# A windowed-attention and feed-forward kernel on eight cores: another order of the setup, and one normalised tile of four moved from VectorE to ScalarE

## Chip, cores and metric

The kernel runs on the 8 cores of one Trainium2 chip. Each core computes half of one of four images and needs nothing from the others. The metric is the time in microseconds of the slowest core; a value is the median over runs. "Setup" below is all that runs before the first band's border copies start.

## What is computed

Four images of 96 channels and 256x256 pixels go through one layer:

```
x = x + conv_and_attention(layernorm_over_channels(x))
t = tokens(x);  t = t + ffn(layernorm(t))
conv_and_attention(x):
    V = Wv x + bv;  Q, K = Wqk x + bqk
    attention in shifted 8x8 windows, 3 heads of 32, softmax(q k / sqrt(32) + bias + mask) v
    bias = relu(REL @ Wm1 + bm1) @ Wm2 + bm2        (relative positions, "position bias")
    conv = 5x5 depthwise convolution of V, reflected borders, + bdw
    return Wp (conv + attention) + bp
ffn: 96 -> 384 -> relu -> 96, inputs and weights rounded to 8 bits (5 exponent, 2 mantissa), sums to 16 bits
```

## The kernel before

A core works on its 128 image rows in four bands of 32. A band has 16 steps of eight windows each. While band b runs its attention steps, the steps also load, normalise and multiply by Wv what band b + 1 needs, the last band excepted. For the first band that work is the setup.

**x units.** The pixels that a band needs come as units of up to four tiles of 128 pixels x 96 channels (load_x, L313; 192 KB each): 22 for a plain band, 27 for the last ("wrap") band. The first five are border units, of which the fifth has a single tile; the others of a plain band all have four. A unit's path: VectorE takes statistics (measure, L766 to L775), GpSimd raises the variance to the power -0.5 (rstd, L954), the tiles are normalised into a ring of three (normalise, L781, on VectorE; normal, L638, on ScalarE, which needs minus mean times rstd from L788), TensorE turns them (L366), ScalarE stores them (store_x), TensorE multiplies by Wv (values, L374), ScalarE stores the values into v_own (store_values). In the setup VectorE and ScalarE take two tiles each of a whole unit, and the tiles of unit u are normalised in the middle of the measuring of unit u + 1 (finish, unit). In the steps VectorE takes all four.

**Setup, order by order.** The order on each engine is the program's, written out by hand. ScalarE issues the two convolution matrices (conv_own 4 x 1536 KB, conv_halo 4 x 768 KB) first, on its own DMA queue q10. SyncE, on queue q1, issues x unit 0, the identity, a row of ones for win, five small position inputs, x units 1 to 3, then wv, pick, masks, w1, w2, b2, b1, wqk, wva, wp, bdw, edges, and then the other x units, each after the unit four before it is normalised. wv, wqk, wva and wp have 97 rows (96 and a bias row). TensorE computes the hidden layer of the position bias (L394) and the near table (L400, L401) first, turns units 0 to 2, computes the bias by products with pick (L410), and then goes unit by unit. ScalarE applies the relu (L668) and stores near before its first unit. VectorE's constants (quantised weights and the bias table, L819 to L842) stand after unit 3. GpSimd clears all of v_own and two other buffers before its first power. TensorE needs the matrices only in the convolution, after the setup.

**The steps.** All engines run one loop over n (L441 scores on TensorE, L889 bias add on VectorE, L896 row maximum, L984 subtraction on GpSimd, L734 exp on ScalarE, L606 turn of the probabilities, L529 product with the values, L918 scaling, L991 conv add on GpSimd, L596 turn, L561 Wp product, L924 residual, then layer norm and ffn of earlier chunks, L939 and L943 among them). VectorE normalises the tiles of unit n - 1 between L924 and L939. ScalarE's order in a step is: copies of the turned probabilities, zt, stores of values, q and k, three ffn copies, ht, store_x, exp, two copies of v_s, and the copy of o16. SyncE issues the load of unit n + 2 at step n.

Of the kernel before, what the change touches and what calls it, by code (L numbers as in the profile page):

```python
# [5 lines left out]
ALU = mybir.AluOpType  # L6
# [23 lines left out]
UNIT = 4  # L30
# [13 lines left out]
LAG = 2  # L44
STEPS = UN + LAG + 4
# [3 lines left out]
def build(nc, xr, xw, wqk, wv, wva, wp, bdw, w1, b1, w2, b2, ident, own, halo, pick, rel, wm1, wm2, bm2, ones, masks,  # L49
          edges, out):  # L50
    ctx = ExitStack()
    with ctx:
# [186 lines left out]

        def measured(n, nxt):  # L240

            return n + 1 if nxt is not None else n - LAG

# [56 lines left out]
        def _(sp):  # L300
# [27 lines left out]
            sp.wait_ge(s_setup_done, 1)  # L328

            def body(band, wrap, nxt):  # L330
# [29 lines left out]
        def _(pe):  # L360
# [31 lines left out]
            pe.wait_ge(s_positions, 16 * 5)  # L392
            for k in range(2):
                mm(ps[:, k, 0:225], wm1_s[:, 128 * k:128 * k + 128], rel_s, start=True, stop=True).then_inc(s_hid, 1)  # L394
            for i in range(WS):
                o = ps[0:120, 2, 3 * i:3 * i + 3]
                for k in range(2):
                    if i == 0:
                        pe.wait_ge(s_hid_e, k + 1)
                    mm(o, hid[:, k, 15 * (7 - i):15 * (15 - i)], wm2_s[:, k, :], start=(k == 0), stop=False)  # L400
                last = mm(o, ones_s[:, 0:120], bm2_s, start=False, stop=True)  # L401
            last.then_inc(s_near, 1)
            pe.wait_ge(s_ident, 16)
            for u in range(3):
                first_turn(u)
            pe.wait_ge(s_near_e, 1)
# [766 lines left out]
```

## Time and profile before

| | |
|---|---|
| median of 3 runs | 994.83 us (994.0 to 997.38) |
| the profiled execution, its own time | 1001.02 us |
| its span, core 0 (slowest) | 999.2 us |
| spans of the other cores | 982.7 to 990.3 us |
| busy, core 0: PE, DVE, ACT, POOL | 82%, 69%, 60%, 59% |
| x load (192 KB), median from issue to landing | 2.5 us |
| conv_own, conv_halo loads, the same | 17.7 us, 29.5 us |

PE is TensorE, DVE VectorE, ACT ScalarE, POOL GpSimd, SP SyncE; a "q" behind one of them is its issuing side, and q1 and q10 are the DMA queues of SyncE and ScalarE. A row of a timeline merges instructions of one kind that follow each other: the time at which they start, their length together, their count behind the x, and in brackets the idle time of the engine before them with what ended it. Busy shares are means over stages with different limits; the kernel alternates between the setup, four convolutions and four loops of steps.

### The profile page before, as it was taken

The page shows a single profiled execution, that of the slowest core. Times are in us where ns is not written, and L with a number is a line of the kernel's source. Part 1 is how long each engine was busy: PE and PEld are TensorE (multiplying, and loading weights), DVE is VectorE, ACT ScalarE, POOL GpSimd, SP SyncE. Part 2 cuts the span into 40 slices and gives each one's busy share as a digit, 9 for nine tenths or more (in the row PEclk, how much of TensorE's full clock was granted, in tenths as well). Part 3 has the DMA queues.
Part 4 walks back from the last instruction along what each step waited for, and adds up shares of the span by engine and source line. Part 5 has one row for each costly group of instructions (what it writes and reads, how often), then busy time and mean ns, then how long its engine had stood idle before and what let it go on. Part 6 is the DMA issues. An engine that isn't in the chain of part 4 may idle for free. (4 is left out here: it accounts for less than half of the span.)

```text
span 999.2 us, 34774 instructions; the slowest of 8 cores (982.7 to 999.2 us)
## 1 busy us (share of the span) xinstructions
PE 823.3 (82%) x13965; PEld 635.9 (64%) x13965; DVE 691.1 (69%) x2417; ACT 594.7 (60%) x1220; POOL 586.0 (59%) x515
## 2 busy tenths in 40 slices
PE   0678888999976888999977988999977797789984
PEld 0566766677754766677755866677755585667762
DVE  0276168999975157999986167899977025478887
ACT  0158037889854046889864046889854103679984
POOL 4133025788885024788886025788887100479998
PEclk9999989999987879999996988999986687999996
DMA  9622611112112711122121611112113360001111
GB/s 270 190 80 65 137 50 42 51 57 73 59 63 64 118 49 50 34 73 68 55 65 57 134 53 41 45 62 74 54 61 95 53 113 23 18 18 53 54 50 55
DMA packets 45860, 70.63 MB, mean 71 GB/s; under 512 B 6976, under 2 KB 44552, under 8 KB 45184
## 3 DMA queue, kind: packets, MB, share of 16 engines
q1 hardware_dynamic: 39073, 51.82, 18.6%
q10 hardware_dynamic: 6624, 16.54, 6.3%
q8 instruction: 114, 1.87, 0.8%
q14 instruction: 49, 0.40, 0.1%
HBM read 41.55 MB, written 12.58 MB: 54 GB/s over the span
## 5 line engine op out<-in xcount | busy, mean ns | idle before, releaser
L616 ACT ACTIVATE kept<-ps 64x256 f32<-64x256 f32 (+3 forms) x384 | 188.0, 490 | 198.2 <-issue 117.9
L616 ACT ACTIVATE area<-ps 128x384 f32<-128x384 f32 (+4 forms) x449 | 221.1, 552 | 132.3 <-PE ps L606 50.6
L954 POOL TENSOR_TENSOR small<-small,power 128x4 f32<-128x4 f32 (+3 forms) x109 | 143.7, 1318 | 94.1 <-DVE small L775 91.3
L984 POOL TENSOR_TENSOR area<-area 128x768 f32<-128x768 f32 x64 | 94.1, 1470 | 89.7 <-DVE area L896 89.3
L781 DVE TENSOR_SCALAR area<-kept,meanvar,small 128x96 f32<-128x96 f32 x315 | 139.1, 496 | 0.3 <-issue 0.3
L860 DVE COPY v_own<-ps 128x476 f32<-128x476 f32 (+2 forms) x58 | 37.9, 657 | 135.3 <-PE ps L473 135.3
L374 PE MATMUL ps<-wv_s,win 97*64 97x96 f32 x1428 | 94.8, 282 | 32.9 <-ACT win L616 28.5
L939 DVE TENSOR_SCALAR area<-area,cols 128x512 f16<-128x512 f16 x192 | 111.6, 634 | 0.2
L1007 POOL CAST area<-area 128x1536 fp8e5<-128x1536 f16 x64 | 96.7, 1511 | 24.8 <-DVE area L939 24.7
L374 PEld LDWEIGHTS ps<-wv_s,win 97*64 97x64 f32 x1428 | 77.2, 159 | 52.2 <-issue 32.6
L889 DVE TENSOR_TENSOR area<-ps,table 128x384 f32<-128x384 f32 x144 | 66.1, 504 | 55.7 <-PE ps L441 53.4
L529 PEld LDWEIGHTS ps<-kept,area 128*64 128x64 f32 x1536 | 69.5, 145 | 43.1 <-issue 38.7
L766 DVE BATCH_NORM_STATS2 stats<-kept 128x6 f32<-128x96 f32 x357 | 65.3, 244 | 45.7 <-DMA kept<-in_xr 35.0
L529 PE MATMUL ps<-kept,area 128*64 128x66 f32 x1536 | 83.6, 238 | 10.4 <-ACT v_own L616 9.4
L429 PE MATMUL ps<-win,wqk_s 97*64 97x512 f32 x256 | 79.2, 696 | 11.0 <-issue 4.2
L975 POOL MEMSET area<- 1x512 f32 x4 | 2.1, 520 | 145.7 <-SPq L337 145.7
L991 POOL TENSOR_TENSOR area<-area,v_own 128x384 f32<-128x384 f32 x64 | 77.7, 1214 | 4.3 <-DVE area L918 4.1
L537 PE MATMUL ps<-area,w_s 96*128 96x512 f16 x192 | 75.5, 424 | 0.4 <-DVE area L889 0.4
L366 PE MATMUL ps<-ident_s,area 128*96 128x128 f32 x357 | 66.8, 318 | 8.7 <-ACT win L616 6.8
L473 PE MATMUL ps<-area,conv_halo 64*64 64x68 f32 (+1 forms) x1536 | 60.7, 231 | 15.4 <-DMA area<-v_own 15.3
L616 ACT ACTIVATE v_own<-ps 128x384 f32<-128x384 f32 (+3 forms) x120 | 55.7, 498 | 23.8 <-PE ps L374 23.8
L473 PEld LDWEIGHTS ps<-area,conv_halo 64*64 64x64 f32 x1536 | 54.1, 137 | 19.8 <-DMA area<-v_own 16.9
(73 smaller groups left out, 1587.8 us busy)
## 6 DMA issues: line engine op xcount, KB each, us to landing
kept<-in_xr SPq DMA_DIRECT2D x93, 192.0 KB, 2.5
area<-in_xw SPq DMA_DIRECT2D x64, 192.0 KB, 2.5
out<-area SPq DMA_DIRECT2D x64, 192.0 KB, 1.9
conv_own<-in_own ACTq DMA_DIRECT2D x4, 1536.0 KB, 17.7
area<-v_own SPq DMA_DIRECT2D x40, 102.0 KB
area<-v_own ACTq DMA_DIRECT2D x40, 102.0 KB
conv_halo<-in_halo ACTq DMA_DIRECT2D x4, 768.0 KB, 29.5
area<-v_own SPq DMA_DIRECT2D x60, 25.5 KB
```

The costliest lines, as they stand in the source:

```text
L374: last = mm(ps[64 * h:64 * h + 64, bank, C * t:C * t + C], normal_x(u, wrap)[:, t, 64 * h:64 * h + 64], wv_s[:], start=True, stop=True)
L429: q = mm(ps[64 * i:64 * i + 64, first, :], wqk_s[:, 64 * i:64 * i + 64], x, start=True, stop=True)
L473: last = mm(out_of(g, k, w), conv_halo[64 * w:64 * w + 64, c0 + k, :], view(area, NB * (c0 + k), 64, (ROW, rows), (1, NB), at=64 * w), sta ...
L529: last = mm(o, pt_s[:, 2 * h + a, 64 * b:64 * b + 64], v_s[back % 2][:, 2 * a + b, :, VH * h:VH * h + VH], start=True, stop=True)
L537: mm(ps[:, bank, :], w1_s[:, 128 * h:128 * h + 128], ht[c3 % 2], start=True, stop=True).then_inc(s_f1, 1)
L616: return nc.scalar.activation(o, i, ACT.Copy, scale=scale)
L781: return v.tensor_scalar(xn[u % XN_RING][:, t, 0:c], xin[u % XIN_RING][:, t, 0:c], meanvar[:, u % 3, 4 + t, 0:1], small[:, u % 3, 2, 4 + t ...
L939: last = v.tensor_scalar(y[:, j, :], y[:, j, :], cols[:, 9 + j:10 + j], 0.0, ALU.add, ALU.max)
L954: gp.tensor_tensor(small[:, k, 2, lo:hi], small[:, k, 1, lo:hi], power[:, lo:hi], ALU.pow).then_inc(s_rl, 1)
L984: gp.tensor_tensor(pp, pp, rowmax.unsqueeze(2).broadcast_to([128, 12, 64]), ALU.subtract).then_inc(s_sub, 1)
L991: gp.tensor_tensor(o_s, o_s, conv_tile(back), ALU.add).then_inc(s_oa, 1)
L1007: gp.tensor_copy(z8[c3 % 2], y16[c3 % 2], saturate=False).then_inc(s_z8, 1)
```

## The change

A constant says after which unit the position bias is computed (POSITIONS_AT = 7) and at which unit the matrices are issued (MATRICES_AT = 2). SyncE sends x unit 1 and wv earlier, units 2 and 3 ahead of the position inputs, and the other eleven small loads three at a time behind x units 4 to 7. ScalarE issues a pair of matrix loads behind each of units 2 to 5. TensorE computes the hidden layer behind unit 7, near behind unit 8 and the bias behind unit 10, in other PSUM banks; VectorE's constants stand behind unit 13. GpSimd clears only the pads and one column of v_own. In the steps ScalarE normalises the fourth tile of every whole x unit, between its v_s copies and its o16 copy; VectorE computes minus mean times rstd for that tile and normalises the other three; VectorE, TensorE and SyncE wait for s_xna as well.

```diff
+POSITIONS_AT, MATRICES_AT = 7, 2
+        def whole(u, wrap):
+            return unit_of(u, wrap)[2] == UNIT
+        def whole_until(u, wrap):
+            return sum(whole(k, wrap) for k in range(u + 1))
...
 SyncE, setup
             load_x(0, 0, False)
             sp.dma_start(ident_s[:], ident).then_inc(s_ident, 16)
+            load_x(0, 1, False)
             sp.dma_start(win[C:C + 1, :, :].rearrange("p b k -> p (b k)"), ones).then_inc(s_ones, 16)
+            sp.dma_start(wv_s[:], wv).then_inc(s_wv, 16)
+            for u in range(2, XIN_RING):
+                load_x(0, u, False)
             for dst, src in [(rel_s, rel), (wm1_s, wm1), (wm2_s, wm2), (bm2_s, bm2), (ones_s, ones[:, 0:128])]:
                 sp.dma_start(dst, src).then_inc(s_positions, 16)
-            for u in range(1, XIN_RING):
-                load_x(0, u, False)
-            loads = [(wv_s, wv), (pick_s, pick), (masks_s, masks), (w1_f, w1), (w2_f, w2), (b2_f, b2), (cols[:, 3:6], b1),
+            loads = [(pick_s, pick), (masks_s, masks), (w1_f, w1), (w2_f, w2), (b2_f, b2), (cols[:, 3:6], b1),
                      (wqk_s, wqk), (wva_s, wva), (wp_s, wp), (cols[0:C, 1:2], bdw), (cols[:, 12:16], edges)]
-            for n, (dst, src) in enumerate(loads):
-                sp.dma_start(dst if isinstance(dst, bass.AP) else dst[:], src).then_inc(s_wv if n == 0 else s_weights, 16)
             for u in range(XIN_RING, UNITS):
                 load_x(0, u, False)
+                for dst, src in loads[3 * (u - XIN_RING):3 * (u - XIN_RING) + 3]:
+                    sp.dma_start(dst if isinstance(dst, bass.AP) else dst[:], src).then_inc(s_weights, 16)
 SyncE, steps
                     if n >= 2 and in_range(n + XIN_RING - 2, nxt):
+                        sp.wait_ge(s_xna, whole_until(n - 2, nxt))
                         load_x(band + 1, n + XIN_RING - 2, True)
 TensorE, setup (positions, near and bias hold what stood in line before, in banks 3 and 4, 7, and 3)
-            for u in range(3):
-                first_turn(u)
...
+            first_turn(0)
+            first_turn(1)
             pe.wait_ge(s_wv, 16)
-            first_values(0)
-            for u in range(3, UNITS):
+            for u in range(2, UNITS):
                 first_turn(u)
                 first_values(u - 2)
+                if u == POSITIONS_AT:
+                    positions()
+                if u == POSITIONS_AT + 1:
+                    near()
+                if u == POSITIONS_AT + 3:
+                    bias()
 TensorE, steps
                         pe.wait_ge(s_xn, n - 1)
+                        pe.wait_ge(s_xna, whole_until(n - 2, nxt))
                         free(6)
                         turn(n - 2, 6, nxt)
 ScalarE, setup
-            for c in range(0, C, CHUNK):
-                act.dma_start(conv_own[:, c:c + CHUNK, :], own[:, c:c + CHUNK, :]).then_inc(s_mats, 16)
-            for c in range(0, C, CHUNK):
-                act.dma_start(conv_halo[:, c:c + CHUNK, :], halo[:, c:c + CHUNK, :]).then_inc(s_mats, 16)
-            for k in range(2):
-                act.wait_ge(s_hid, k + 1)
-                nc.scalar.activation(hid[:, k, :], ps[:, k, 0:225], ACT.Relu).then_inc(s_hid_e, 1)
-            act.wait_ge(s_near, 1)
-            copy(near_s, ps[0:120, 2, 0:24]).then_inc(s_near_e, 1)
...
                 if k >= 3:
                     store_values(k - 3, (k - 3) % 3)
+                if k == POSITIONS_AT:
+                    for part in range(2):
+                        act.wait_ge(s_hid, part + 1)
+                        nc.scalar.activation(hid[:, part, :], ps[:, 3 + part, 0:225], ACT.Relu).then_inc(s_hid_e, 1)
+                if k == POSITIONS_AT + 2:
+                    act.wait_ge(s_near, 1)
+                    copy(near_s, ps[0:120, 7, 0:24]).then_inc(s_near_e, 1)
+                if MATRICES_AT <= k < MATRICES_AT + C // CHUNK:
+                    c = CHUNK * (k - MATRICES_AT)
+                    act.dma_start(conv_own[:, c:c + CHUNK, :], own[:, c:c + CHUNK, :]).then_inc(s_mats, 16)
+                    act.dma_start(conv_halo[:, c:c + CHUNK, :], halo[:, c:c + CHUNK, :]).then_inc(s_mats, 16)
 ScalarE, steps (ahead of the o16 copy)
+                    if in_range(n - 1, nxt) and whole(n - 1, nxt):
+                        u = n - 1
+                        act.wait_ge(s_nm, whole_until(u, nxt))
+                        if u >= XN_RING:
+                            act.wait_ge(s_back, u + 1 - XN_RING)
+                        nc.scalar.activation(xn[u % XN_RING][:, 3, :], xin[u % XIN_RING][:, 3, :], ACT.Identity,
+                                             bias=small[:, u % 3, 0, 7:8], scale=small[:, u % 3, 2, 7:8]).then_inc(s_xna, 1)
 VectorE, setup
-                if u == 3:
+                if u == POSITIONS_AT + 6:
                     constants()
 VectorE, steps
                         if n >= 3:
                             dve.wait_ge(s_xn, n - 2)
+                            dve.wait_ge(s_xna, whole_until(n - 3, nxt))
...
                         dve.wait_ge(s_rl, measured(u, nxt))
+                        if whole(u, nxt):
+                            v.scalar_tensor_tensor(small[:, u % 3, 0, 7:8], meanvar[:, u % 3, 7:8, 0], -1.0,
+                                                   small[:, u % 3, 2, 7:8], ALU.mult, ALU.mult).then_inc(s_nm, 1)
...
-                        for t in range(unit_of(u, nxt)[2]):
+                        for t in range(3 if whole(u, nxt) else unit_of(u, nxt)[2]):
                             last = normalise(u, t)
 GpSimd
-            gp.memset(v_own[:], 0.0)
+            gp.memset(v_own[:, 0:PAD], 0.0)
+            gp.memset(view(v_own, PAD + ROW - 1, 128, (ROW, WROWS + 2)), 0.0)
+            gp.memset(v_own[:, PAD + (WROWS + 2) * ROW:], 0.0)
```

## Rows read from the trace of the kernel before

**Rows 1.** DMA view of 0 to 50 us (40 slices), then of 10 to 20 us (packets, MB, share).

```profile
DMA  0698999999899999898999999998589920000003
...
q10 hardware_dynamic: 276, 3.04, 93.7%
q1 hardware_dynamic: 276, 0.13, 5.8%
```

**Rows 2.** Timeline of SyncE's DMA issues in the setup: start, length, what.

```profile
6.11 29.42 SPq L325 DMA_DIRECT2D area<-in_pick  x1
...
39.19 3.28 SPq L325 DMA_DIRECT2D wva_s<-in_wva  x1
42.52 3.39 SPq L325 DMA_DIRECT2D wp_s<-in_wp  x1
```

**Rows 3.** Timeline of VectorE in the setup.

```profile
30.73 0.74 DVE L766 BATCH_NORM_STATS2 stats<-kept 128x6 f32<-128x96 f32 x4 [17.54 <-DMA kept<-in_xr]
...
51.12 0.23 DVE L819 CAST identh_s<-ident_s 128x128 f16<-128x128 f32 x1 [7.47 <-DMA cols<-in_edges]
...
56.27 0.26 DVE L766 BATCH_NORM_STATS2 stats<-kept 128x6 f32<-128x96 f32 x1 [0.21 <-DVE table L842]
...
60.51 0.73 DVE L766 BATCH_NORM_STATS2 stats<-kept 128x6 f32<-128x96 f32 x4
```

**Rows 4.** Timeline of ScalarE and its DMA issues in the setup.

```profile
0.74 2.50 ACTq L663 DMA_DIRECT2D conv_own<-in_own  x4
3.27 2.77 ACTq L665 DMA_DIRECT2D conv_halo<-in_halo  x4
...
40.88 0.19 ACT L616 ACTIVATE area<-ps 120x24 f32<-120x24 f32 x1 [10.80 <-PE ps L401]
...
99.35 0.74 ACTq L287 DMA_DIRECT2D area<-v_own  x1
```

**Rows 5.** Timeline of TensorE in the setup.

```profile
27.82 1.86 PE L394 MATMUL ps<-area 3*128 3x225 f32 x4 [27.82 <-DMA area<-in_ones]
29.61 1.08 PE L400 MATMUL ps<-area 128*120 128x3 f32 x4
...
51.23 2.86 PE L410 MATMUL ps<-area 120*64 120x24 f32 x29 [5.59 <-DMA cols<-in_edges]
...
77.92 1.09 PE L366 MATMUL ps<-ident_s,area 128*96 128x128 f32 x4
...
95.25 0.61 PE L366 MATMUL ps<-ident_s,area 128*96 128x128 f32 x4 [0.33 <-ACT win L616]
```

**Rows 6.** Timeline of VectorE in the first band's steady steps.

```profile
194.98 1.07 DVE L889 TENSOR_TENSOR area<-ps,table 128x384 f32<-128x384 f32 x3
...
200.31 1.91 DVE L781 TENSOR_SCALAR area<-kept,meanvar,small 128x96 f32<-128x96 f32 x4
...
204.45 1.01 DVE L889 TENSOR_TENSOR area<-ps,table 128x384 f32<-128x384 f32 x2
...
270.55 1.07 DVE L889 TENSOR_TENSOR area<-ps,table 128x384 f32<-128x384 f32 x3
```

**Rows 7.** Timelines of GpSimd, TensorE and ScalarE in the same steps.

```profile
200.89 1.27 POOL L991 TENSOR_TENSOR area<-area,v_own 128x384 f32<-128x384 f32 x1
...
193.85 0.80 PE L441 MATMUL ps<-kept 32*64 32x64 f32 x48
203.44 0.80 PE L441 MATMUL ps<-kept 32*64 32x64 f32 x48
...
203.28 0.87 ACT L616 ACTIVATE area<-ps 128x384 f32<-128x384 f32 x2 [0.73 <-PE ps L606]
```

**Rows 8.** Groups by line and form, 0 to 110 us: count, busy us and mean ns, idle.

```profile
L781 DVE TENSOR_SCALAR area<-kept,meanvar,small 128x96 f32<-128x96 f32 x42 | 13.3, 324 | 0.0
L788 DVE SCALAR_TENSOR_TENSOR small<-meanvar,small 128x4 f32<-128x4 f32 x22 | 2.9, 132 | 1.0 <-POOL small L954 0.9
L638 ACT ACTIVATE area<-kept,small 128x96 f32<-128x96 f32 x42 | 16.9, 457 | 13.0 <-DVE small L788 13.0
```

More of the change, by code:

```diff
@@ L390, in first_values @@
                 values(u, u % 3)
-            pe.wait_ge(s_positions, 16 * 5)
-            for k in range(2):
-                mm(ps[:, k, 0:225], wm1_s[:, 128 * k:128 * k + 128], rel_s, start=True, stop=True).then_inc(s_hid, 1)
-            for i in range(WS):
-                o = ps[0:120, 2, 3 * i:3 * i + 3]
-                for k in range(2):
[L398 to L401, printed above, removed]
@@ L402, in _, with positions @@
-            last.then_inc(s_near, 1)
-            pe.wait_ge(s_ident, 16)
-            for u in range(3):
-                first_turn(u)
-            pe.wait_ge(s_near_e, 1)
-            pe.wait_ge(s_weights, 16 * 11)
-            for half in range(2):
-                for j in range(WS):
-                    last = mm(ps[64 * half:64 * half + 64, 3, 24 * j:24 * j + 24], pick_s[:, half, j, :], near_s,
-                              start=True, stop=True)
-            last.then_inc(s_bias, 1)
+            def positions():
+                pe.wait_ge(s_positions, 16 * 5)
+                for k in range(2):
+                    mm(ps[:, 3 + k, 0:225], wm1_s[:, 128 * k:128 * k + 128], rel_s, start=True, stop=True).then_inc(s_hid, 1)
@@ new lines, in near, with bias @@
+            def near():
+                for i in range(WS):
+                    o = ps[0:120, 7, 3 * i:3 * i + 3]
+                    for k in range(2):
+                        if i == 0:
+                            pe.wait_ge(s_hid_e, k + 1)
+                        mm(o, hid[:, k, 15 * (7 - i):15 * (15 - i)], wm2_s[:, k, :], start=(k == 0), stop=False)
+                    last = mm(o, ones_s[:, 0:120], bm2_s, start=False, stop=True)
+                last.then_inc(s_near, 1)
+            def bias():
+                pe.wait_ge(s_near_e, 1)
+                pe.wait_ge(s_weights, 16 * 11)
+                for half in range(2):
+                    for j in range(WS):
+                        last = mm(ps[64 * half:64 * half + 64, 3, 24 * j:24 * j + 24], pick_s[:, half, j, :], near_s,
+                                  start=True, stop=True)
+                last.then_inc(s_bias, 1)
@@ L660, in store_values @@
                 last.then_inc(s_ve, 1)
-            for c in range(0, C, CHUNK):
-                act.dma_start(conv_own[:, c:c + CHUNK, :], own[:, c:c + CHUNK, :]).then_inc(s_mats, 16)
-            for c in range(0, C, CHUNK):
-                act.dma_start(conv_halo[:, c:c + CHUNK, :], halo[:, c:c + CHUNK, :]).then_inc(s_mats, 16)
-            for k in range(2):
-                act.wait_ge(s_hid, k + 1)
-                nc.scalar.activation(hid[:, k, :], ps[:, k, 0:225], ACT.Relu).then_inc(s_hid_e, 1)
-            act.wait_ge(s_near, 1)
-            copy(near_s, ps[0:120, 2, 0:24]).then_inc(s_near_e, 1)
             act.wait_ge(s_ones, 16)
```

## The prediction

> **What bounds the kernel now.** I read three stretches of the slowest core, core 0, each with the view that shows who waits for whom: the setup (first to 99.35 us, where the first band's border copies start), the steady attention steps, and their tail. The page's chain of waits covers only the last 15 us, so the stretches are followed.
>
> In the setup ScalarE issues both convolution matrices before anything else, 9.4 MB on its own queue q10, and until they have come the x units stand still. The counts to look at are those of 10 to 20 us: both queues moved 276 packets, but q10's carried 3.04 MB and q1's 0.13 MB [rows 1]. Work is shared packet by packet, and a matrix packet is a whole 12 KB row. In the 40 slices of 0 to 50 us the DMA engines are full until 40 us [rows 1], with the matrices until about 36 us. SyncE meets the same thing: its load of pick waits 29.42 us, to 35.5 us, for a place in its queue, and wva and wp wait 3.28 and 3.39 us with no matrix left [rows 2]. Those two have 97 rows, and I read these waits as one DMA ring taking 97 packets in a row, about 0.034 us each. VectorE waits 17.54 us for x unit 1, idles until the constants start at about 51 us, and measures unit 4 at 56.27 us and unit 7 at 60.51 us [rows 3]. TensorE computes the position bias inside this wait: hidden layer 1.86 us, near table from 29.61 us until ScalarE takes it at 40.88 us, pick product 2.86 us [rows 4, 5]. So those 16 us are nearly free today. From unit 5 on TensorE and ScalarE pace the units: a turn costs 1.09 us up to that of unit 11 at 77.92 us and 0.61 us from there to that of unit 21 at 95.25 us [rows 5], 1.73 us a unit. The granted-clock column says 1.00 for both, so I go by the lengths, which differ by nearly the two levels, 1.2 and 2.4 GHz.
>
> In the steady steps (the seventh to fifteenth of each of the three bands that prepare a next one, 27 in all) VectorE doesn't idle before the next bias add: its row at 204.45 us has no idle time [rows 6]. One step is 204.45 - 194.98 = 9.47 us, and (270.55 - 194.98) / 8 = 9.45 us on average. But the scores it adds to ended at 203.44 + 0.80 = 204.24 us [rows 7], 0.21 us earlier; a step before, the lead is 194.98 - 194.65 = 0.33 us. Behind VectorE stands a second ring of waits: statistics, GpSimd's power and conv add (until 202.16 us), the turn of the attended values, the turn of the probabilities, the scores [rows 7]. It takes about 9.2 us.
>
> **The change, part by part.**
>
> *Memsets, order of the small loads.* GpSimd clears two pads and a column in place of 9,862 columns, and x units 0 to 3 and wv go before the matrices. These remove the first 27 us of waiting, but what counts is when unit 7 can be measured.
>
> *The matrices move behind units 2 to 5.* ScalarE now issues eight loads, about 5.3 us of its time [rows 4], in four pairs. The first pair goes out after the third unit's normalisation and the first store: with x loads that land in 2.5 us (page, table above), units 4 to 7 measured 1.4 us apart [rows 3] and the one-ring load of wv ahead, I put that at 15 us. The transfer took 35 us beside a nearly empty q1, so it ends near 48 us (bounds 45 and 51). SyncE issues x unit 6 and then wqk, wva and wp on the same condition, so all of it lands in the contended time. Each of 16 rings carries 64 matrix rows, and so lets through 64 packets of q1: 8 of unit 6 and 56 of wqk. The remaining 41 and the 194 of wva and wp follow at 0.034 us, 8 us [rows 2]. Unit 7, queued behind wp, lands at 55 us (bounds 50 and 58) against a measurement at 60.51 us today. The gain that is left of 27 us is some 5.5 us. The Trainium skill (DMA: Bandwidth & Descriptors, Why a DMA increments its semaphore by 16 and not by 1) says that a copy uses the largest number of rings up to 16 that divides its outer dimension; 97 is then one ring, and the trace agrees (3.28 us for 37.5 KB, against 2.5 us for 192 KB). The same page (Queues, rings and completion order) has a ring keep its turn for some 9 to 17 descriptors; the matched packet counts don't decide it, and wqk would then end 2 us earlier.
>
> *Positions, near, bias move into the loop.* They stand in TensorE's order between units, so their time is paid by all units behind. The hidden layer holds TensorE 1.86 us and ScalarE some 4 us. The near table is 24 tiny products with their weight loads, 40.88 - 29.61 = 11.3 us at the slow length; at the fast one half, 6 us. The bias is 32 products, 3.2 us or 1.7 us. Walking the units from 55 us at today's slow pace: unit 8 turned at 66, near 69 to 80, units 9 and 10 turned and the bias done at 88.5 us, or 85 us if TensorE is fast from 80 us. Only then comes the turn of unit 11, today at 77.92 us: 7 to 10.6 us late, whereas unit 8 was still early. The rest keeps today's pace. VectorE's constants (5.1 us, from 51.12 us to 56.27 us [rows 3]) go after unit 13; VectorE is then three units ahead, which covers them. Setup: **+8 us**, bounds +2 (TensorE fast before near, and near 6 us) and +12.
>
> *A tile of an x unit goes to ScalarE.* VectorE loses one of four 128x96 tensor-scalars, which take 1.91 us together in a step, 0.48 us each, against 0.32 us in the setup (the bounds; I take the first, which stands where the edit does); it gains one instruction that takes 132 ns over 4 columns, here with 1 [rows 6, 8]. It is 0.35 us shorter, but can use only the lead of the scores, 0.33 and 0.21 us, less some 0.04 us for the signal, mean 0.23 us, before it waits for them. 27 x 0.23 = **-6.2 us**. ScalarE gains one 128x96 activation, 0.46 us by its mean in the setup [rows 8], placed before the o16 copy; it idles 0.73 us ahead of the next probabilities [rows 7], which covers it. If that cover is gone, the probabilities' copy and what follows are late. The last unit of each of three bands, whose tiles nothing covers before its turn, gives 0.3 us: **-0.8 us**. Steps outside these wait for the scores already: nothing.
>
> *New waits.* VectorE, TensorE and SyncE wait on s_xna one step or more after ScalarE's tile; behind SyncE's stand loads needed two steps later. Nothing, bounds 0 and +1 us. The eight loads hold back ScalarE in the setup only while it waits anyway.
>
> The sum against the profiled execution: 1001.02 us (span 999.2 and 1.8 around it) + 8 - 7 = 1002 us. That run is 6.2 us over the median of 994.83 us, so the same change on the median gives 996 us.
>
> **The rivals.**
>
> *A, the forecast:* longer setup, shorter steps, 996 us, own range 990 to 1002. For it: equal packet counts and the spare 0.2 us. Chance 0.5.
>
> *B, the loads pass the matrices.* If wqk, wva and wp are through before the first matrix row (they need 291 x 0.034 = 10 us alone), x unit 7 comes during the transfer, near 30 us, and near and positions hide as today. Then eight loads of q1 pass by 48 us, unit 9 is measured 15 us earlier than today, bias and constants cost 5 back: setup -7 to -10, total 979 to 983 us. Against it: the same semaphores release both. Chance 0.15.
>
> *C, fast TensorE from the start.* The length of a turn fell only at the twelfth unit; if near finds it fast, setup is +2 and the total 990 us. Against it: today near itself and the units after it ran slow. Chance 0.17.
>
> *D, slower: ScalarE becomes the bound of the steps.* Its place is between exp and the probabilities' copy. It has 0.73 us there [rows 7]; the tile takes 0.46, and the shorter step another 0.23. From a cost of 0.73 us for the tile with its waits on, all the gain is lost, and from 0.5 us some, and with setup +8 to +12 the total is 1003 to 1007 us. Against it: the tile's inputs are ready when ScalarE comes to it. Chance 0.18.
>
> **How the numbers follow.** The measurement tells about 0.3% (3 us) from no change. Faster by more: all of B, most of C (0.12), 0.05 of A: 0.32. Within: 0.27 of A, 0.05 of C: 0.32. Slower: 0.18 of A and D: 0.36. The range 982 to 1007 us leaves out the low half of B and little more.
>
> **What would show it.** Step by step: the first matrix issue near 15 us; unit 7 measured near 55 us and idle time ahead of it given to a DMA; wqk, wva, wp issues that wait long; a wait of ScalarE of about 9 us for the near products; the border copies start near 107 us in place of 99.35; steps of 9.2 us with VectorE waiting for the scores. Wrong would be: x units that flow between 16 and 48 us, near at the short length, or steps still 9.44 us.

## The result, and the profile after

The kernel after takes **1009.81 us** (median of 4 runs, 1005.36 to 1012.51) against 994.41 us for the kernel before (median of 4, 992.9 to 997.38). The ratio is **1.0147, 95% interval 1.0099 to 1.0195**: slower, and outside the range of 982 to 1007 us. Some executions of every kernel here are longer at a lower clock on the cores of one half of the chip; the ratios leave them out, the medians keep them. The profiled execution took 1012.51 us with a span of 1010.7 us, on core 4; the cores' spans go from 989.1 to 1010.7 us. The head of its page, and the row of VectorE's 512-column tensor-scalars:

```profile
span 1010.7 us, 34911 instructions; the slowest of 8 cores (989.1 to 1010.7 us)
...
PEclk9555897999997797999987889999987687979996
...
L979 DVE TENSOR_SCALAR area<-area,cols 128x512 f16<-128x512 f16 x192 | 120.7, 681 | 0.3 <-ACT area L643 0.2
```

The second to fourth slices, from 25 to 100 us, were granted 0.5 of TensorE's full speed.

The setup first, on core 0, as in the rows of before. Timeline of SyncE's issues and VectorE's statistics (start, length; in brackets the idle time ahead and what ended it); [rows 2, 3] hold the same of before:

```profile
15.35 0.29 SPq L338 DMA_DIRECT2D wqk_s<-in_wqk  x1
15.68 24.78 SPq L338 DMA_DIRECT2D wva_s<-in_wva  x1
40.50 9.05 SPq L338 DMA_DIRECT2D wp_s<-in_wp  x1
49.65 2.30 SPq L322 DMA_DIRECT2D kept<-in_xr  x1
```

```profile
31.60 0.74 DVE L802 BATCH_NORM_STATS2 stats<-kept 128x6 f32<-128x96 f32 x4 [13.46 <-DMA kept<-in_xr]
55.02 0.74 DVE L802 BATCH_NORM_STATS2 stats<-kept 128x6 f32<-128x96 f32 x4 [21.67 <-DMA kept<-in_xr]
```

Wqk, wva and wp have 97 rows. The issue of wqk takes 0.29 us; those of wva and wp behind it take 24.78 and 9.05 us, beside the matrices, and x unit 7 stands behind them. It is measured at 55.02 us. ScalarE (compare [rows 4]):

```profile
13.43 0.43 ACTq L707 DMA_DIRECT2D conv_own<-in_own  x1
...
79.07 0.19 ACT L643 ACTIVATE area<-ps 120x24 f32<-120x24 f32 x1 [10.49 <-PE ps L418]
```

And TensorE, core 0 (compare [rows 5]; L378 is the turn of a unit, L408 the hidden layer, L417 and L418 near, L427 the bias):

```profile
61.86 1.86 PE L408 MATMUL ps<-area 3*128 3x225 f32 x4
65.45 1.06 PE L378 MATMUL ps<-ident_s,area 128*96 128x128 f32 x4 [1.73 <-ACT win L643]
...
67.92 0.96 PE L417 MATMUL ps<-area 128*120 128x3 f32 x4
...
78.47 0.56 PE L418 MATMUL ps<-area 1*120 1x3 f32 x2
...
83.82 3.15 PE L427 MATMUL ps<-area 120*64 120x24 f32 x32
86.90 1.09 PE L378 MATMUL ps<-ident_s,area 128*96 128x128 f32 x4
...
106.90 1.09 PE L378 MATMUL ps<-ident_s,area 128*96 128x128 f32 x4
```

Unit 8 turns at 65.45 us, near holds TensorE from 67.92 to 79.03 us, unit 11 turns at 86.90 us. That is the forecast walk. What follows is not: the turns of units 12 to 20 come 2.50 us apart at the long length, where before unit 11 was the last long one and the units behind it took 1.73 us [rows 5]. The granted clock shows it on core 4, the slowest. This is its table of stretches (busy time of each engine, then the granted clock, the DMA share and GB/s), and below it its turns:

```profile
80.00:90.00 10.00, 10.00 (x92) 8.50 (x91) 5.54 (x35) 4.34 (x12) 1.17 (x1) 0.50 0.22 61
90.00:100.00 10.00, 10.00 (x82) 7.59 (x81) 8.79 (x67) 6.96 (x18) 5.13 (x5) 0.50 0.24 66
100.00:105.00 5.00, 4.38 (x60) 3.17 (x59) 3.63 (x27) 4.93 (x14) 2.06 (x3) 0.94 0.21 68
```

```profile
97.16 1.09 PE L378 MATMUL ps<-ident_s,area 128*96 128x128 f32 x4
99.66 1.06 PE L378 MATMUL ps<-ident_s,area 128*96 128x128 f32 x4
101.67 0.61 PE L378 MATMUL ps<-ident_s,area 128*96 128x128 f32 x4
103.43 0.61 PE L378 MATMUL ps<-ident_s,area 128*96 128x128 f32 x4 [0.34 <-ACT win L643]
```

At 0.50 (1.2 GHz) a turn takes 1.06 to 1.09 us and TensorE has no idle time; in the stretch that reads 0.94 it takes 0.61 us from 101.67 us on, at 2.4 GHz, and then waits for ScalarE. So on this core the lengths tell the level, and on core 3, whose column reads 0.50 until 100 us, they do too. On the other six, core 0 among them, the column says 1.00 with the same two lengths, and so it does on all eight in the profile before.

The long turns account for the whole of what follows unit 11. The cores of after had 2 to 10 of them from unit 11 on; core 2 with two took 22.1 us from there to the border copies, core 0 with ten 28.6 us. A straight line through the eight cores gives 20.95 us and 0.78 us for each long turn, against 20.9 to 21.4 us before. VectorE's constants, which now stand behind unit 13, leave nothing over.

Now the steady steps. On every core a step takes 9.35 us against 9.45 us before: 0.10 us gained, not 0.23. VectorE still has no idle time before the bias add. Timeline of VectorE on core 5, one step (L817 the three tiles, L979 the 512-column tensor-scalars):

```profile
225.55 1.72 DVE L817 TENSOR_SCALAR area<-kept,meanvar,small 128x96 f32<-128x96 f32 x3
227.20 2.12 DVE L979 TENSOR_SCALAR area<-area,cols 128x512 f16<-128x512 f16 x3
...
229.50 1.01 DVE L925 TENSOR_TENSOR area<-ps,table 128x384 f32<-128x384 f32 x2
```

GpSimd on the same core (L994 power, L1033 conv add, L1037 minus the mean, L1043 times the scale):

```profile
224.40 1.65 POOL L994 TENSOR_TENSOR small<-small,power 128x8 f32<-128x8 f32 x1 [0.53 <-DVE small L811]
226.02 1.19 POOL L1033 TENSOR_TENSOR area<-area,v_own 128x384 f32<-128x384 f32 x1
227.16 0.83 POOL L1037 TENSOR_TENSOR area<-area,meanvar 128x384 f32<-128x384 f32 x1
228.07 0.83 POOL L1043 TENSOR_TENSOR kept<-area,small 128x384 fp8e5<-128x384 f32 x1
```

Three tiles take 1.72 us where four took 1.91 [rows 6], though one takes 0.32 us in the setup [rows 8]. The same stretch, instruction by instruction, from the third tile to the last tensor-scalar:

```profile
226.03 1.25 DVE L817 TENSOR_SCALAR area<-kept,meanvar,small 128x96 f32<-128x96 f32 x1
227.20 0.95 DVE L979 TENSOR_SCALAR area<-area,cols 128x512 f16<-128x512 f16 x1
228.07 0.98 DVE L979 TENSOR_SCALAR area<-area,cols 128x512 f16<-128x512 f16 x1
228.97 0.34 DVE L979 TENSOR_SCALAR area<-area,cols 128x512 f16<-128x512 f16 x1
```

The first two tiles took 0.32 us each, while GpSimd ran its power. The third goes on until 227.28 us, 0.07 us after the end of the conv add. The first two tensor-scalars end at 228.15 and 229.05 us, 0.15 us after the ends of L1037 and L1043; the last, with no GpSimd instruction beside it, takes 0.34 us. Over seven steady steps on this core, 21 of the 42 tensor-scalars and tiles took 0.32 to 0.34 us, and each of the other 21 ended 0.06 to 0.15 us after a GpSimd instruction did. Over the whole kernel the mean of L979 is 681 ns.

So the last tensor-scalar ends at 229.32 us, 0.42 us after GpSimd's L1043 (228.90 us). The kernel before has the same distance. Its VectorE on core 5, in two steps running, and its GpSimd in the first of them:

```profile
224.70 2.57 DVE L781 TENSOR_SCALAR area<-kept,meanvar,small 128x96 f32<-128x96 f32 x4
227.19 1.44 DVE L939 TENSOR_SCALAR area<-area,cols 128x512 f16<-128x512 f16 x3
...
234.16 1.91 DVE L781 TENSOR_SCALAR area<-kept,meanvar,small 128x96 f32<-128x96 f32 x4
235.99 2.11 DVE L939 TENSOR_SCALAR area<-area,cols 128x512 f16<-128x512 f16 x3
```

```profile
227.28 0.93 POOL L1001 TENSOR_TENSOR kept<-area,small 128x384 fp8e5<-128x384 f32 x1
```

228.63 - 228.21 = 0.42 us again. Read line by line, L781 varies from 1.91 to 2.57 us and L939 from 1.44 to 2.11 us, but together they take 3.93 and 3.94 us. That is the mark of a wait that lies inside instructions: the records show it as busy time, not as idle time. The four tiles in 1.91 us were three of 0.32 to 0.33 us and one of 1.20 us.

### The profile page after: what moved, and what is told of

Same layout as the page of the kernel before. It is cut to its first block and busy times, and to the rows that moved or that the text cites. A ratio compares the mean times of both kernels' runs of the same rounds, so it can differ in the third digit from the quotient of the medians.

```text
span 1010.7 us, 34911 instructions; the slowest of 8 cores (989.1 to 1010.7 us)
## 1 busy us (share of the span) xinstructions
PE 828.2 (82%) x13965; PEld 641.6 (63%) x13965; DVE 684.3 (68%) x2417; ACT 625.0 (62%) x1287; POOL 574.6 (57%) x517
## 5 line engine op out<-in xcount | busy, mean ns | idle before, releaser
L994 POOL TENSOR_TENSOR small<-small,power 128x4 f32<-128x4 f32 (+3 forms) x109 | 144.3, 1323 | 114.9 <-DVE small L811 112.3
L386 PE MATMUL ps<-wv_s,win 97*64 97x96 f32 x1428 | 97.3, 288 | 32.9 <-ACT win L643 29.1
L979 DVE TENSOR_SCALAR area<-area,cols 128x512 f16<-128x512 f16 x192 | 120.7, 681 | 0.3 <-ACT area L643 0.2
L378 PE MATMUL ps<-ident_s,area 128*96 128x128 f32 x357 | 68.2, 322 | 51.3 <-ACT win L643 38.6
L817 DVE TENSOR_SCALAR area<-kept,meanvar,small 128x96 f32<-128x96 f32 (+1 forms) x248 | 110.0, 489 | 0.1
L455 PE MATMUL ps<-win,wqk_s 97*64 97x512 f32 x256 | 77.0, 677 | 8.9 <-ACT area L643 2.5
L378 PEld LDWEIGHTS ps<-ident_s,area 128*96 128x96 f32 x357 | 43.4, 147 | 60.5 <-DVE area L817 38.7
L1033 POOL TENSOR_TENSOR area<-area,v_own 128x384 f32<-128x384 f32 x64 | 76.4, 1194 | 6.3 <-DVE area L955 6.3
```

The source lines that it names most:

```text
L378: last = tp(ps[0:C, bank, 128 * t:128 * t + 128], xn[u % XN_RING][:, t, :], ident_s[:])
L386: last = mm(ps[64 * h:64 * h + 64, bank, C * t:C * t + C], normal_x(u, wrap)[:, t, 64 * h:64 * h + 64], wv_s[:], start=True, stop=True)
L455: q = mm(ps[64 * i:64 * i + 64, first, :], wqk_s[:, 64 * i:64 * i + 64], x, start=True, stop=True)
L817: return v.tensor_scalar(xn[u % XN_RING][:, t, 0:c], xin[u % XIN_RING][:, t, 0:c], meanvar[:, u % 3, 4 + t, 0:1], small[:, u % 3, 2, 4 + t ...
L979: last = v.tensor_scalar(y[:, j, :], y[:, j, :], cols[:, 9 + j:10 + j], 0.0, ALU.add, ALU.max)
L994: gp.tensor_tensor(small[:, k, 2, lo:hi], small[:, k, 1, lo:hi], power[:, lo:hi], ALU.pow).then_inc(s_rl, 1)
```

## The experiments

Twelve experiments; ten of them are in this table, e9 and e12 further down. Means over the eight cores of the profiled execution, in us, of what the setup did; the last two columns are the median and the ratio to the kernel before on the same chip. "Long turns" counts those of unit 11 and later at the long length; the border copies end the setup.

| kernel | unit 7 measured | unit 11 turned | from there to border copies | long turns | border copies | median | ratio, 95% interval |
|---|---|---|---|---|---|---|---|
| before | 60.1 | 76.4 | 21.0 | 0.1 | 97.4 | 994.4 | 1 |
| after | 54.5 | 86.3 | 24.8 | 5.0 | 111.2 | 1009.8 | 1.0147 [1.0099, 1.0195] |
| e1_steps_only | 59.9 | 75.9 | 20.9 | 0 | 96.8 | 994.1 | 1.0013 [0.9978, 1.0048] |
| e2_setup_only | 53.8 | 84.9 | 24.8 | 4.6 | 109.8 | 1008.5 | 1.0128 [1.0067, 1.0188] |
| e3_near_early | 54.6 | 71.0 | 24.1 | 3.4 | 95.0 | 991.8 | 0.9969 [0.9931, 1.0007] |
| e6_busy_wait | 53.7 | 69.4 | 24.6 | 4.2 | 94.0 | 991.2 | 0.9932 [0.9908, 0.9956] |
| e4_split97 | 42.7 | 75.2 | 24.6 | 3.6 | 99.8 | 999.1 | 1.0045 [1.0016, 1.0075] |
| e5_split_near3 | 43.4 | 63.5 | 24.4 | 3.5 | 88.0 | 983.0 | 0.9855 [0.9807, 0.9902] |
| e8_before_split | 54.7 | 71.3 | 21.2 | 0.4 | 92.5 | 987.9 | 0.9944 [0.9898, 0.9991] |
| e7_matrices8 | 20.6 | 49.8 | 44.0 | 9.5 | 93.8 | 992.4 | 0.9961 [0.9928, 0.9994] |
| e10_matrices4 | 20.9 | 57.2 | 28.2 | 5.8 | 85.4 | 985.0 | 0.9853 [0.9812, 0.9895] |
| e11_matrices4_old_steps | 20.7 | 57.2 | 28.8 | 6.6 | 86.0 | 984.1 | 0.9852 [0.9821, 0.9882] |

**Which half of the change costs.** e1 is the kernel before with the steps of after; e2 is the kernel before with the setup of after.

```diff
 e1, on the kernel before
-                        for t in range(unit_of(u, nxt)[2]):
+                        for t in range(3 if whole(u, nxt) else unit_of(u, nxt)[2]):
...
 e2, on the kernel before
+POSITIONS_AT, MATRICES_AT = 7, 2
...
```

> The kernel before with the steps' part alone (ScalarE normalises the fourth tile). Theory S, by the changed kernel's trace: VectorE's three tiles take 1.72 us where four took 1.91 us, since one of them waits for the end of GpSimd's conv add, so a steady step falls only from 9.44 to 9.34 us: 27 x 0.1 = 3 us less, ratio 0.997, setup as before (97 us on the median core). Rival, the forecast's sum: 9.2 us a step, 6 to 7 us less, ratio 0.993. Rival, ScalarE as the bound: no gain or a loss, ratio 1.000 to 1.003.

> The kernel before with the setup's part alone. Theory: the whole loss is here, the border copies start at 106 to 116 us in place of 95 to 99 (mean +14 us), and the total is 14 to 18 us longer, ratio 1.014 to 1.018. Rival: part of the loss comes from the steps (the new waits), then this one is under 1.010.

The setup alone costs 1.3% and brings the border copies 12.4 us later; the steps alone, with the steady step at 9.35 us, can't be told from no change in the total. In the trace the steps of the three bands that prepare a next one take 3.0 us less than before from first to last bias add, summed and in the mean of the cores, in e1 as in after. So the loss is the setup's, and the gain of the steps is less than half of what was forecast.

**What in the setup.** e3 computes the hidden layer behind unit 4 and near behind unit 5, in the wait for the loads; bias, constants and matrices stay. e6 has them behind units 3 and 4, and adds 80 products of the identity with itself behind near, which nothing reads.

```diff
 e3
-POSITIONS_AT, MATRICES_AT = 7, 2
+POSITIONS_AT, MATRICES_AT = 4, 2
-                if u == POSITIONS_AT + 3:
+                if u == 10:
...
-                if u == POSITIONS_AT + 6:
+                if u == 13:
 e6, with POSITIONS_AT = 3
                     near()
+                    for _ in range(80):
+                        tp(ps[:, 4, 0:128], ident_s[:], ident_s[:])
```

> The changed kernel with the hidden layer behind unit 4 and the near table behind unit 5, both inside the wait for unit 7's load (near from 36 to 48 us, nothing else to do for TensorE), bias and constants where they were. Theory N, the near table in the unit loop costs its 11.2 us and the hidden layer 3 to 4 us, and puts off the moment from which TensorE's turns take 0.61 us: the border copies start 14 to 20 us earlier, at 92 to 98 us, and the total is 14 to 20 us under the changed kernel, ratio to before 0.995 to 1.001. Rival: the later load of unit 7 costs it, then this gains under 5 us and the ratio stays over 1.010.

> The changed kernel with the hidden layer behind unit 3 and near behind unit 4, and then 80 products of the identity with itself (128x128, into a bank that nobody reads) that fill TensorE's wait from 33 to about 54 us. They add work that the reference doesn't have and change no output. Theory G, TensorE's turns are slow because it did too little before them: its turns take 0.61 us from unit 6 on instead of from 76 to 87 us, ten units save up to 0.8 us each, and the border copies start at 86 to 91 us against 95 us with the early near table alone; ratio 0.986 to 0.993. Rival: the small 20-column or idle stretches don't matter and the length falls at some time of its own (near 78 us as before): border copies at 95 us or later.

In e3 x unit 7 comes at the same time as in after (54.6 and 54.5 us) and unit 11 turns 15.3 us earlier: near's 11.1 us and some 3.6 us of the hidden layer with its relus, which now lie in the wait. That is the exposed work, measured. Yet 24.1 us follow unit 11, not 21.0: long turns stay.

e6 asks whether TensorE can be kept fast over the wait. Its timeline of TensorE on core 1, and the stretches:

```profile
37.22 10.38 PE L443 MATMUL ps<-ident_s 128*128 128x128 f32 x80
47.44 0.60 PE L378 MATMUL ps<-ident_s,area 128*96 128x128 f32 x4
...
56.11 1.06 PE L378 MATMUL ps<-ident_s,area 128*96 128x128 f32 x4 [7.26 <-ACT win L645]
```

```profile
48.00:56.00 8.00, 0.85 (x17) 0.66 (x16) 2.22 (x16) 1.02 (x4) 0.66 (x1) 0.87 0.35 89
56.00:64.00 8.00, 7.47 (x52) 5.38 (x52) 7.63 (x57) 6.12 (x17) 4.82 (x6) 0.50 0.34 101
64.00:74.00 10.00, 8.16 (x129) 6.73 (x128) 8.64 (x57) 7.65 (x20) 3.66 (x4) 1.00 0.29 81
```

The added products ran at the short length (0.13 us each) and so did the turn behind them, 0.60 us. Then came 7.26 us without work, and the next turn was long again, at a clock of 0.50 until 64 us. The forecast of short turns from unit 6 on missed: 4.2 turns from unit 11 on were long, and the filler bought nothing measurable over e3. The level that the filler ran at did not survive the gap.

**The loads of 97 rows.** e4 is the kernel after with wv, wqk, wva and wp each loaded as 96 rows and 1 row; e5 also has near in the wait; e8 is the kernel before with the split alone.

```diff
-            sp.dma_start(wv_s[:], wv).then_inc(s_wv, 16)
+            sp.dma_start(wv_s[0:C, :], wv[0:C, :]).then_inc(s_wv, 16)
+            sp.dma_start(wv_s[C:C + 1, :], wv[C:C + 1, :]).then_inc(s_wv, 16)
...
-                    sp.dma_start(dst if isinstance(dst, bass.AP) else dst[:], src).then_inc(s_weights, 16)
+                    if dst is wqk_s or dst is wva_s or dst is wp_s:
+                        sp.dma_start(dst[0:C, :], src[0:C, :]).then_inc(s_weights, 16)
+                        sp.dma_start(dst[C:C + 1, :], src[C:C + 1, :]).then_inc(s_weights, 16)
...
 e5 also
-POSITIONS_AT, MATRICES_AT = 7, 2
+POSITIONS_AT, MATRICES_AT = 3, 2
```

> The changed kernel with each 97-row load (wv, wqk, wva, wp) split into 96 rows and 1. Theory R, one ring takes 97 packets in a row and each packet waits for a matrix packet: with 6 packets a ring in place of 97 the loads pass, SyncE's wait of 24.8 us for wva goes, unit 7 is measured near 30 us instead of 55, unit 8 near 40 us, units flow at one per 3 to 5 us until the matrices are in near 46 us, near is hidden in part, and the border copies start 10 to 25 us earlier than in the changed kernel. Rival, the matrices hold back the x units as such: unit 7 comes at 45 us or later and the gain is under 5 us.

> The changed kernel with the 97-row loads split into 96 rows and 1 and with the hidden layer behind unit 3 and near behind unit 4, so both repairs together. Theory: they are two costs of their own. Near runs from 22 to 33 us, where TensorE waits for unit 6; unit 7 is measured at 42 us, and the border copies start 10 us earlier than with the early near table alone (95 us), at 82 to 88 us; ratio to before 0.984 to 0.990. Rival: behind 42 us the x units wait for the matrices anyway (every one of their loads shares packet by packet), then units 8 and 9 come near 55 us and the gain over the early near table alone is under 4 us.

> The kernel before with its four 97-row loads split into 96 rows and 1. Theory R: the drain of wv, wqk, wva, wp on one ring (about 9 us from 39 to 48 us) goes, edges land near 43 us instead of 51 us, VectorE's constants start 7 to 9 us earlier, and the border copies start at 88 to 91 us instead of 97 us: ratio 0.990 to 0.994. Rival: these loads run beside something else that ends as late, then no change.

SyncE's issues in e4, core 0:

```profile
15.95 0.31 SPq L340 DMA_DIRECT2D wva_s<-in_wva  x1
...
16.63 0.31 SPq L340 DMA_DIRECT2D wp_s<-in_wp  x1
...
17.37 0.35 SPq L322 DMA_DIRECT2D kept<-in_xr  x1
```

Two issues of 24.78 and 9.05 us have become 0.31 us each, beside the same matrices, and unit 7 is issued at 17.37 us in place of 49.65. It is measured only 11.8 us earlier, at 42.7 us, where the forecast had it near 30: its own load landed after 25 us, at 42.5 us on core 0. So the loads of 97 rows held back what stood behind them, and the matrices hold back the x loads as well; that half of the rival is true. In the kernel before the split gives 5.4 us at unit 7 and 5.1 at unit 11. The two repairs nearly add: near in the wait took the border copies 16.2 us back, the split 11.4, and both together, e5, 23.2 us; the kernel is then 1.45% under the one before.

**The matrices later.** e7 issues them behind units 8 to 11, e10 behind units 4 to 7 (near's copy two units later), e11 is e10 with the steps of before.

```diff
 e7, on e5
-POSITIONS_AT, MATRICES_AT = 3, 2
+POSITIONS_AT, MATRICES_AT = 3, 8
 e10, on e5
+POSITIONS_AT, MATRICES_AT = 3, 4
-                if k == POSITIONS_AT + 2:
+                if k == POSITIONS_AT + 4:
```

> As the kernel with both repairs, with the matrices issued behind units 8 to 11 instead of 2 to 5. Theory R: the small loads and units 4 to 10 pass before a matrix row is in the queues, unit 7 is measured near 25 us, near hides behind nothing but takes 11 us, units 11 and up are slowed to one per 4 to 5 us for about 33 us (their loads give one packet for one of 12 KB or 6 KB), and the border copies start at 75 to 85 us, ratio 0.975 to 0.990. Rival: the x loads starve in the same way a few units later, and the setup ends where that of the kernel with both repairs does (within 3 us).

> The kernel with both repairs (97-row loads split, hidden layer behind unit 3 and near behind unit 4), with the matrices behind units 4 to 7 instead of 2 to 5 and ScalarE's copy of near two units later. Theory R: the six small loads that shared the contended time (48 of 64 packets a ring) are through before the matrices, so in the same 31 us the x units 7 to 14 pass, one per 4 us, near is hidden beside them, and the border copies start at 76 to 84 us against 88 us with both repairs; ratio to before 0.975 to 0.983. Rival: the x loads starve as with the matrices behind unit 8 (93.8 us) or the slow turns set the pace, then 88 us or later, ratio 0.985 or more.

> The same setup with the steps of the kernel before (VectorE all four tiles). Theory S: the steps' part is worth 0.1 us in each of 27 steady steps and loses some 1 us in the tail of the third band, so this one is 0 to 3 us slower than the one above, ratio 0.000 to 0.003 higher, with steady steps of 9.45 us. Rival: ScalarE's tile costs as much as it gains, the two ratios agree within 0.001.

Without the matrices in the way unit 7 is measured at 20.6 us and unit 11 turns at 49.8 us. The transfer then meets the later units: 44.0 us follow unit 11, and the border copies start at 93.8 us, not at the 75 to 85 forecast. In e10 unit 7 is as early (20.9 us), the border copies start at 85.4 us (forecast 76 to 84), and the total is that of e5. Three places of the matrices give 88.0, 85.4 and 93.8 us: the 9.4 MB can be moved about in the setup, but x units or TensorE wait for them somewhere. e11 against e10 says again that the new steps are worth nothing that can be measured in the total (984.1 and 985.0 us); in the trace the same three loops take 1.7 us less.

**What sets the step.** e9 is the kernel after, and leaves out the third tile of each whole unit in the steps. e12 makes GpSimd's subtraction of the mean over one column of 96, so that for the others it is left out, and the scaling behind it reads the tile without it; VectorE's work is untouched.

```diff
 e9
-                        for t in range(3 if whole(u, nxt) else unit_of(u, nxt)[2]):
+                        for t in range(2 if whole(u, nxt) else unit_of(u, nxt)[2]):
 e12
-                        gp.tensor_tensor(tc, t_ring[c1 % T_RING], meanvar[:, n % 3, 0:4, 0:1].broadcast_to([128, 4, C]),
+                        gp.tensor_tensor(tc[:, :, 0:1], t_ring[c1 % T_RING][:, :, 0:1], meanvar[:, n % 3, 0:4, 0:1],
...
-                        gp.tensor_tensor(h8[c1 % 2], tc, small[:, n % 3, 2, 0:4].unsqueeze(2).broadcast_to([128, 4, C]),
+                        gp.tensor_tensor(h8[c1 % 2], t_ring[c1 % T_RING], small[:, n % 3, 2, 0:4].unsqueeze(2).broadcast_to([128, 4, C]),
```

> The changed kernel with VectorE normalising two tiles of a whole x unit in the steps instead of three; the third is left out (so the values of later bands are wrong there), ScalarE does the fourth as before. Theory L: a VectorE tensor-scalar that meets a running GpSimd instruction waits for that instruction's end, so VectorE's stretch between the residual add and the row of relus is set by the end of GpSimd's conv add (1.19 us) and not by the number of tiles: two tiles and three relus together take nearly what three tiles and three relus took (3.8 us), and the steady step stays at 9.30 to 9.35 us. Rival, the sum of the work as forecast: 0.32 us less on VectorE, the step falls to about 9.17 us, where the scores end it.

> The kernel after, with GpSimd's subtraction of the mean in the steps made over one column in place of 96 (what it leaves out: the subtraction for the other 95 columns; the multiplication by the scale behind it reads the uncentred tile). VectorE's work is untouched. Theory G (the step is a ring VectorE, GpSimd, VectorE: statistics end, then GpSimd's power 1.65, conv add 1.19, subtraction 0.83 and scaling 0.83 us run without a gap, and VectorE's last tensor-scalar of 512 columns ends some 0.3 us after the last of them, because a tensor-scalar that meets a running GpSimd instruction goes on only when that has ended; then 4.4 us of VectorE to the next statistics: 9.35 us in all): the ring loses up to 0.7 us, the three tiles and the three 512-column tensor-scalars of VectorE get shorter although nothing of them changed, and the step falls until the scores bound it, to 9.15 to 9.20 us with idle time of VectorE before the bias add; total some 4 to 6 us under the kernel after (1009.8), 1003 to 1006. Rival V (VectorE's instructions simply are as long as they are, and the step is the sum of them): the step stays 9.35 us, the tensor-scalars keep 1.72 and 2.12 us, total 1009 to 1012. Setup end stays near 110 us in both.

VectorE in e9, core 5 (L817 with two tiles, two steps running):

```profile
219.98 1.56 DVE L817 TENSOR_SCALAR area<-kept,meanvar,small 128x96 f32<-128x96 f32 x2
221.46 2.11 DVE L979 TENSOR_SCALAR area<-area,cols 128x512 f16<-128x512 f16 x3
...
229.18 0.56 DVE L817 TENSOR_SCALAR area<-kept,meanvar,small 128x96 f32<-128x96 f32 x2
229.66 3.04 DVE L979 TENSOR_SCALAR area<-area,cols 128x512 f16<-128x512 f16 x3
```

VectorE in e12, core 5:

```profile
218.99 1.79 DVE L817 TENSOR_SCALAR area<-kept,meanvar,small 128x96 f32<-128x96 f32 x3
220.70 1.51 DVE L979 TENSOR_SCALAR area<-area,cols 128x512 f16<-128x512 f16 x3
...
222.61 1.02 DVE L925 TENSOR_TENSOR area<-ps,table 128x384 f32<-128x384 f32 x2
```

| kernel | tiles on VectorE | tiles and tensor-scalars together, us | steady step, us |
|---|---|---|---|
| before | 4 | 3.93, 3.94 | 9.45 |
| after | 3 | 3.77 | 9.35 |
| e9_two_tiles | 2 | 3.59, 3.52 | 9.29 |
| e12_short_subtract | 3 | 3.22 | 9.22 |

The second tile taken away gives 0.06 us of step. In one of e9's two steps the remaining second tile waits (1.56 us for the two) and the tensor-scalars take 2.11 us; in the next the tiles take 0.56 us and the unchanged tensor-scalars 3.04. But 0.63 us taken from GpSimd's subtraction shortens VectorE's unchanged instructions by 0.55 us together: the three tiles go from 1.72 to 1.79 us, the tensor-scalars from 2.12 to 1.51. The step loses 0.13 us, and there the scores take over: they end at 221.78 + 0.80 = 222.58 us, and the bias add starts at 222.61 us. So the step of after is one ring. VectorE from L983 to the end of its statistics takes 4.4 us, then GpSimd's four instructions run without a gap up to 238.24 us, and the next L983 starts at 238.57 us. The step itself was foreseen at 9.15 to 9.20 us and came out at 9.22.

e12 takes 1000.16 us, ratio 1.0051 [1.0021, 1.008], with its setup about as long as in after (110.1 us); 1003 to 1006 us was foreseen. e9 was run once, 1006.24 us. Its span less its setup is 879.0 us, median of the cores, against 888.7, far more than the steady steps gave. In the traces the three loops, from first to last bias add, are 1.4 us shorter than in after with e9 and 4.0 with e12. The stretches behind them, from the last bias add to the next convolution, in which the last units of a band are still prepared, are 6.7 and 4.2 us shorter. What bounds those stretches stays open, and the totals of e9 and e12 are no measure of the steady step.

## Why the prediction was wrong

*What bounds the setup of before: right.* Behind the transfer of the matrices the loads of 97 rows cost time (without their waits, in e8, unit 7 comes 5.4 us earlier), and near lay in a wait.

*The loads move behind units 2 to 5: right.* First pair at 13.43 us (forecast 15), unit 7 measured at 55.02 us (forecast 55), wva and wp waiting 34 us between them. In the mean of the cores unit 7 is 5.6 us earlier than before, as forecast. Rival B is out: wva and wp did not pass the matrices. (By its own terms, 994.83 - 7 and a setup of -7 to -10, its total would have been 978 to 981 us, not 979 to 983; nothing hangs on that.)

*Near, bias and hidden layer move between units: right in mechanism, short by 1.9 us.* Near at 67.92 to 79.03 us (forecast 69 to 80) and the turn of unit 11 at 86.90 us (forecast 85 to 88.5) are core 0's, +9.0 us. But core 0 of before was a late core: in the mean unit 11 goes from 76.4 to 86.3 us, +9.9. The setup term was +8.

**"The rest keeps today's pace": the first step that failed.** It took for granted that turns get short at unit 11, because they did so before. Counted from unit 11 on, 5.0 of them were long in the mean in place of 0.1, and 10 in place of 1 on core 0, each 0.8 us dearer: from unit 11 to the border copies 24.8 us in place of 21.0, +3.8 us. Rival C had the sign the other way. In all the setup grew by 13.8 us in the mean, beyond the bound of +12, and on core 0 from 99.35 to 115.53 us, where 107 was forecast. The turns get short neither at a fixed unit nor at a fixed time. In before, on core 0, they run on from 58.3 us and get short at 80; in after they start at 57.39 us with near among them and get short between 87 and 110 us by core. In e8 unit 11 turns 5.1 us earlier than in before and is short on six of the eight cores all the same.

*The steps, -6.2 and -0.8 us: the second that failed, a term mis-sized.* "VectorE is 0.35 us shorter" charged busy time as work. The 0.48 us was a mean of tiles of 0.32 us and one that waited for GpSimd's conv add, and the wait stayed with the third tile. The steady step gave 0.10 us in place of 0.23, 2.7 us over 27 steps; the three loops gave 3.0 us and the stretches behind them 0.4, where 7 stood. Even that doesn't show in the whole: the median span less the setup went from 887.6 to 888.7 us, the mean from 889.7 to 888.2. The 0.32 us of a tile in the setup [rows 8] against 0.48 us in the step was the evidence, and it was used as a bound only.

*Rival D: not what happened.* ScalarE's tile does take the 0.73 us ahead of the probabilities' copy, but the step got shorter, not longer, and e12 reaches 9.22 us with the same tile on ScalarE.

*The sum.* +13.8 from the setup and between -3 and 0 from the rest, where +8 and -7 stood. Of the 15.4 us between the medians that leaves 1.6 to 4.6 us unexplained, within the interval of the ratio (9.8 to 19.4 us).

What stays open is what exactly lifts TensorE's clock here. In after the long turns last until 87.2 to 109.9 us by core, in programs that are alike. Near's place alone doesn't decide it, since e3 and e5, with near in the wait, still have 3.4 and 3.5 long turns from unit 11 on, and e8, with the order of before, 0.4. No kernel tried isolates the condition. Whether the granted clock of the six cores whose column reads 1.00 was really 0.50 rests on the equal lengths alone.

## What to carry to other kernels

Work that is moved out of a wait is paid in full, and can be paid again by the engine's clock; put small products with nothing to hide them where a load is awaited anyway (e3, worth 16 us of setup here), and don't assume that a speed-up seen at one place of a program comes at the same place once the order changes. Busy time of VectorE beside a running GpSimd is not all work: if two neighbouring groups vary in length and their sum doesn't, list the instructions one by one and look for the instruction of the other engine at whose end they go on, and shorten that one. A load whose row count has no large factor costs its queue most when a big transfer runs beside it; splitting off one row was worth about 10 us in the new order and 6 in the old (interval 1 to 10).

## What the runs showed of the hardware

**VectorE's tensor-scalars wait for GpSimd, inside their own records.** In after, a 128x512 tensor-scalar took 0.34 us with GpSimd idle and 0.95 and 0.98 us beside its subtraction and its scaling, with an end 0.15 us after theirs; 0.63 us less of GpSimd's work made the tiles and tensor-scalars 0.55 us shorter together. The Trainium skill (SBUF — State Buffer, Who interferes with whom) says that a tensor_scalar can run in a mode that takes a port pair shared with GpSimd, and that whichever of the two starts first holds it for its whole instruction while the other is blocked. For GpSimd's conv add, subtraction and scaling the trace agrees. For its power it doesn't: that instruction ran from 224.40 to 226.05 us, and the two tiles that VectorE began meanwhile, at 225.55 and 225.79 us, took 0.32 us each, as without GpSimd.

**TensorE's level falls in a gap and can be slow to come back.** In e6, on core 1, it read 1.00 over the filler, fell to 0.50 in 7.26 us without work, and read 0.50 from 56 to 64 us. On core 4 of after it read 0.50 until 100 us, while TensorE was busy for all of 80 to 100 us.

**A load of 97 rows behind another such load blocks its issuer.** Beside the matrices wqk was issued in 0.29 us, but the issues of wva and wp behind it took 24.78 and 9.05 us, where without the matrices they took 3.28 and 3.39 us [rows 2]; split into 96 rows and one they took 0.31 us each. The Trainium skill (DMA: Bandwidth & Descriptors, Why a DMA increments its semaphore by 16 and not by 1) has a copy use the largest number of rings, up to 16, that divides its outer dimension: 1 for 97 rows, 16 for 96. The trace agrees.
